# Half of the outer sequences dispatched: eight routed segments instead of six, and 16 dense rounds instead of 32

### Which function is being tuned?

```python
x = x + 0.5 * ffn(layernorm(x))           # each token: its best 2 of 8 experts
x = x + mixer(layernorm(x))               # 9 gates, values shifted along the sequence
x = x + 0.5 * ffn(layernorm(x))           # the same experts again

def ffn(x):
    logits = tokens @ router_w.T
    topk_vals, topk_idx = top_k(logits, 2)
    weights = softmax(topk_vals)
    h = gelu(einsum('td,edf->etf', tokens, w1))      # 128 -> 256
    out_all = einsum('etf,efd->etd', h, w2)          # 256 -> 128
    output = sum(weights * out_all at topk_idx)

def mixer(x):
    v = x @ value_W.T
    gates = sigmoid(x @ gate_W.T)                    # 9 of them
    out = sum over 9 shifts of roll(v, -s) * gate
    return layernorm(out) * gamma + beta
```

### What does the change do?

The first half of pass 0 and the first half of pass 7 stay dense, in 8 rounds each. The second halves become routed segments of their own: 15 tiles (8 of rows, 7 of padding) in 8 steps. There are now eight routed segments with 88 steps of two tiles where there were six with 72. Three more steps without tiles stand behind every segment; the tables may place routing and mixer work there. Steps are numbered through (`step_of`), and all tables, the order of VectorE's calls and the order of GpSimd's moves are new. Four of the closing dense rounds stand behind the last segment, four are placed in steps 86 to 103.

```diff
-    TILES = TOPK * TPS + E - 1
-    PAIRS = (TILES + 1) // 2
-    NSEG = 2 * BATCH - 1
-    TAIL = NSEG
-    NG = (NSEG - 1) * PAIRS
-    NDENSE = 2 * E
+    ROUTES = 2 * BATCH
+    EXTRA = 3
+    LAST = ROUTES - 1
+    NDENSE = E
...
-    RANK_AT = {(1, 6): 3, (2, 7): 4, (4, 1): 5, (5, 4): 6}
+    RANK_AT = {-8: 0, -4: 1, 3: 2, 14: 3, 47: 4, 59: 5, 77: 6, 88: 7}
...
-    ROUNDS_AT = {(6, 6): 1, (6, 10): 1, (6, 11): 1}
+    ROUNDS_AT = {86: 1, 98: 1, 101: 1, 103: 1}
...
-    MOVES = [("to", 1), ("to", 2), ("to", 3), ("beta", 0), ("from", 1), ("beta", 1), ("to", 4), ("from", 2), ("from", 3), ("to", 5), ("beta", 3), ("beta", 2), ("from", 4), ("to", 6), ("from", 5), ("from", 6)]
+    MOVES = [("to", 0), ("to", 1), ("to", 2), ("from", 0), ("to", 3), ("from", 1), ("beta", 0), ("beta", 1), ("from", 2), ("to", 4), ("beta", 2), ("from", 3), ("to", 5), ("beta", 3), ("from", 4), ("to", 6), ("from", 5), ("to", 7), ("from", 6), ("from", 7)]
...
+    def parts_of(r):
+
+        return (1,) if r in (0, LAST) else (0, 1)
+
+    def tiles_in(r):
+        return TOPK * HT * len(parts_of(r)) + E - 1
...
+    def step_of(G):
+
+        return G + EXTRA * place_of(G)[0]
...
             for G in range(NW):
                 load_w1(G)
-            load_rows(1)
+            load_rows(0)
...
+            for r in range(ROUTES):
+                turn_rows(FIRST[r])
+                turn_rows(FIRST[r] + 1)
+                up(FIRST[r])
+                for G in range(FIRST[r], FIRST[r + 1]):
+                    p = step_of(G)
+                    if p in ROUTE_AT:
+                        turn_norm(*ROUTE_AT[p])
+                    if G + 2 < FIRST[r + 1]:
                         turn_rows(G + 2)
+                    if G + 1 < FIRST[r + 1]:
                         up(G + 1)
+                    if G > FIRST[r]:
                         down(G - 1)
+                    extras(p)
+                down(FIRST[r + 1] - 1)
+                for p in extra_steps(r):
+                    if p in ROUTE_AT:
+                        turn_norm(*ROUTE_AT[p])
+                    extras(p)
```

More of the change, by code:

```diff
@@ new lines, in macaron_program @@
+    RANK_AT = {-8: 0, -4: 1, 3: 2, 14: 3, 47: 4, 59: 5, 77: 6, 88: 7}
+    MIXW_AT = {-3: 0, -2: 2, 1: 1}
+    NORM2_AT = {23: 0, 42: 1, 49: 2, 66: 3}
+    MIXED_AT = {34: 0, 52: 1, 68: 2, 81: 3}
+    UNITS_AT = {}
+    UNITS_AT[0] = {23: 1, 24: 1, 25: 7, 26: 3, 27: 1, 28: 3, 29: 3, 30: 1}
+    UNITS_AT[1] = {42: 3, 43: 3, 44: 3, 45: 3, 46: 3, 47: 1, 48: 3, 49: 1}
+    UNITS_AT[2] = {52: 2, 54: 5, 55: 7, 56: 4, 57: 1, 58: 1}
+    UNITS_AT[3] = {67: 4, 68: 5, 69: 1, 70: 4, 72: 1, 73: 2, 75: 2, 76: 1}
@@ new lines, in tiles_in, with pairs_in, extra_steps @@
+    def tiles_in(r):
+        return TOPK * HT * len(parts_of(r)) + E - 1
+    def pairs_in(r):
+        return (tiles_in(r) + 1) // 2
+    FIRST = [sum(pairs_in(i) for i in range(r)) for r in range(ROUTES + 1)]
+    PAIRS, TILES, NG = max(pairs_in(r) for r in range(ROUTES)), max(tiles_in(r) for r in range(ROUTES)), FIRST[ROUTES]
+    assert all(pairs_in(r) % NY == 0 for r in range(ROUTES))
+    def step_of(G):
+        return G + EXTRA * place_of(G)[0]
+    def extra_steps(r):
+        return range(FIRST[r + 1] + EXTRA * r, FIRST[r + 1] + EXTRA * (r + 1))
@@ new lines, in place_of, with tiles_of, chunk, use_of @@
+    def place_of(G):
+        r = max(i for i in range(ROUTES) if FIRST[i] <= G)
+        return r, G - FIRST[r]
+    def tiles_of(G):
+        r, q = place_of(G)
+        return 2 if q < pairs_in(r) - 1 or tiles_in(r) % 2 == 0 else 1
+    def chunk(r):
+        return 2 * pairs_in(r) // CHUNKS
+    def use_of(r):
+        return r // 2
+    def seq_of(r):
+        return r % BATCH
+    def scattered(r):
+        return 16 * TOPK * HT * sum(len(parts_of(i)) for i in range(r % 2, r + 1, 2))
+    def gathered(r, h):
+        return 16 * TOPK * HT * sum(h in parts_of(i) for i in range(r % 2, r + 1, 2))
@@ L67, in units_at, with combined, rounds_at @@
+    def combined(r, h=1):
+        return sum(len(parts_of(i)) for i in range(r)) + parts_of(r).index(h) + 1
+    def units_at(p):
         for s, at in UNITS_AT.items():
-            if (n, q) in at:
-                before = sum(c for k, c in at.items() if k < (n, q))
-                return s, range(before, before + at[n, q])
+            if p in at:
+                before = sum(c for k, c in at.items() if k < p)
+                return s, range(before, before + at[p])
         return 0, range(0)
-    def rounds_at(n, q):
-        before = NDENSE + sum(c for k, c in ROUNDS_AT.items() if k < (n, q))
-        return range(before, before + ROUNDS_AT.get((n, q), 0))
+    def rounds_at(p):
+        before = NDENSE + sum(c for k, c in ROUNDS_AT.items() if k < p)
+        return range(before, before + ROUNDS_AT.get(p, 0))
@@ L184, in macaron_program @@
         s_w, s_rt, s_mixw, s_gb = (sem(f"{k}_in") for k in ("weights", "router", "mix_weights", "gamma_beta"))
-        s_zeros, s_xs0 = sem("zeros_ready"), [sem(f"xs_cleared_{k}") for k in range(2)]
+        s_zeros, s_xs0 = sem("zeros_ready"), [sem(f"xs_cleared_{k}") for k in ("0", "1", "0_rest", "1_rest")]
+        NZ, NZ_ALL = tiles_in(0) // 4 + 1, -(-TILES // 4)
         s_clear, s_ident, s_const = sem("consts_cleared"), sem("ident_ready"), sem("dve_consts_ready")
@@ L206, in x_seq, with turn_extras @@
             return x_res[:, b * TPS:(b + 1) * TPS, :]
+        def turn_extras(p):
+            keys = []
+            if p in MIXW_AT:
+                keys.append(("mixw", MIXW_AT[p]))
+            if p in MIXED_AT:
+                keys += [("mixed", MIXED_AT[p], k) for k in range(2)]
+            if p in NORM2_AT:
+                keys += [("norm2", NORM2_AT[p], k) for k in range(2)]
+            return keys
         def turn_uses():
             keys = [("router", 0), ("route", 0, 0), ("route", 0, 1)]
[L211 to L225, removed]
+            for p in range(-NDENSE, 0):
+                if p in ROUTE_AT:
+                    keys.append(("route", *ROUTE_AT[p]))
+                if p in MIXW_AT:
+                    keys.append(("mixw", MIXW_AT[p]))
@@ L226, in turn_uses, with product_extras @@
             return {key: i for i, key in enumerate(keys)}
+        def product_extras(p):
+            s, units = units_at(p)
+            return [("mix", s, i) for i in units] + [("dense", i, k) for i in rounds_at(p) for k in range(FH)]
         def product_uses():
             keys = [("dense", i, k) for i in range(NDENSE) for k in range(FH)]
[L230 to L237, removed]
+            for r in range(ROUTES):
+                keys.append(("up", FIRST[r]))
+                for G in range(FIRST[r], FIRST[r + 1]):
+                    if G + 1 < FIRST[r + 1]:
+                        keys.append(("up", G + 1))
+                    keys += product_extras(step_of(G))
+                for p in extra_steps(r):
+                    keys += product_extras(p)
@@ L242, in down_uses @@
             keys = [("dense", i) for i in range(NDENSE)]
[L243 to L248, removed]
+            for r in range(ROUTES):
+                for G in range(FIRST[r], FIRST[r + 1]):
+                    if G > FIRST[r]:
+                        keys.append(("down", G - 1))
+                    keys += [("dense", i - 1) for i in rounds_at(step_of(G)) if i > NDENSE]
+                keys.append(("down", FIRST[r + 1] - 1))
+                keys += [("dense", i - 1) for p in extra_steps(r) for i in rounds_at(p) if i > NDENSE]
             keys += [("dense", i - 1) for i in LATE if i > NDENSE] + [("dense", 2 * NDENSE - 1)]
@@ L266, in _, with clear @@
         def _(sp):
[L267 to L271, removed]
+            def clear(k, chunks):
+                for c in chunks:
+                    w = min(4, TILES - 4 * c)
+                    sp.dma_start(xs_tiles[k][:, 4 * c:4 * c + w, :],
+                                 zeros[:, 0:w * W].rearrange("p (n d) -> p n d", d=W)).then_inc(s_xs0[k if c < NZ else 2 + k], 16)
             def load_x(b):
@@ L284, in _ @@
             sp.wait_ge(s_zeros, 1)
-            clear(1)
+            clear(0, range(NZ))
+            clear(1, range(NZ_ALL))
             load_x(2)
-            clear(0)
             load_x(3)
+            clear(0, range(NZ, NZ_ALL))
             sp.dma_start(mix_raw[:, 0:1, :], value_W.rearrange("(u e) d -> e u d", e=P)).then_inc(s_mixw, 16)
@@ L316, in store_y @@
                 n, q = place_of(G)
-                if n >= 3 and q == 0:
-                    sp.wait_ge(s_comb, 2 * (n - 2))
+                if n >= 2 and q == 0:
+                    sp.wait_ge(s_comb, combined(n - 2))
                 sp.wait_ge(s_yread, G + 2)
@@ L321, in store_y, with store_out @@
                 sp.dma_start(ys_tiles[n % 2][:, 2 * q:2 * q + t, :], y_tiles[:, 4 * r:4 * r + t, :]).then_inc(s_ystore[r], 16)
[L323 to L331, removed]
+            def store_out(r, h):
+                sp.wait_ge(s_comb, combined(r, h))
```

(217 more changed lines are left out.)

193 lines of the change are left out of this document (63 added, 130 removed).

### Where does the old version spend its time?

One profiled execution on the slowest core, in us unless ns is written; L12 is line 12 of the kernel. 1 busy time (PEld: TensorE's weight loads), 2 busy tenths in 40 slices (PEclk: granted clock), 3 DMA queues, 4 the chain that ended last, 5 costly groups with the idle time before them and its releaser, 6 DMA issues. The chain is left out here.

```text
span 435.3 us, 8770 instructions
## 1 busy us (share of the span) xinstructions
PE 380.3 (87%) x2333; PEld 297.7 (68%) x2333; DVE 287.0 (66%) x1054; ACT 213.1 (49%) x486; POOL 195.8 (45%) x204
## 2 busy tenths in 40 slices
PE   2999999999998489999669997869987499999996
PEld 1687787858757477487667757648666487877775
DVE  7956846876697655984985889866797913133533
ACT  2343344476565256667426664626763155533331
POOL 0004721750377720477726776118776057137300
PEclk9999999999999899999959999869998599999999
DMA  7995661334767954345783444873532967331300
GB/s 229 208 214 109 154 188 26 105 109 122 208 183 167 242 156 106 109 130 166 207 251 92 114 137 134 193 209 107 161 108 76 245 188 200 96 86 50 102 2 24
DMA packets 82958, 62.14 MB, mean 143 GB/s; under 512 B 6744, under 2 KB 79328, under 8 KB 82912
## 3 DMA queue, kind: packets, MB, share of 16 engines
q1 hardware_dynamic: 76192, 46.84, 41.9%
q0 software_dynamic: 6720, 14.74, 12.5%
HBM read 38.94 MB, written 20.52 MB: 137 GB/s over the span
## 5 line engine op out<-in xcount | busy, mean ns | idle before, releaser
L1032 POOL DMA_INDIRECT xs<-xn,slot x96 | 96.7, 1008 | 108.7 <-issue 64.1
L1044 POOL DMA_INDIRECT g<-ys,slot x96 | 94.1, 980 | 82.2 <-issue 82.2
L398 PE MATMUL ps_u<-xT,w1s 128*128 128x128 f32 x552 | 80.9, 293 | 6.9 <-ACT xT L558 4.0
L574 ACT ACTIVATE hT<-ps_u 128x512 f32<-128x512 f32 x72 | 41.7, 580 | 79.7 <-PE ps_d L408 66.3
L398 PEld LDWEIGHTS ps_u<-xT,w1s 128*128 128x128 f32 x552 | 74.1, 208 | 9.7 <-ACT xT L558 5.1
L408 PE MATMUL ps_d<-w2s,hT 128*128 x552 | 77.0, 284 | 0.1
L464 PE MATMUL ps_u<-xm,mixT 128*128 128x512 f32 x160 | 73.0, 595 | 1.3 <-ACT xm L558 1.3
L408 PEld LDWEIGHTS ps_d<-w2s,hT 128*128 128x128 f32 x552 | 71.1, 200 | 2.9 <-issue 2.9
L494 PEld LDWEIGHTS ps_d<-w2s,hd 128*128 128x128 f32 x512 | 61.9, 192 | 14.4 <-issue 14.4
L830 DVE SCALAR_TENSOR_TENSOR x_res<-ps_d,w_all,x_res 128x128 f32<-128x128 f32 x128 | 36.0, 343 | 52.9 <-PE ps_d L494 52.6
L639 ACT ACTIVATE hd<-ps_u 128x512 f32<-128x512 f32 x64 | 38.2, 597 | 56.3 <-PE ps_u L483 56.3
(11 more groups left out here) (99 smaller groups left out, 307.0 us busy)
## 6 DMA issues: line engine op xcount, KB each, us to landing
w1s<-in_L_ffn_w_dram SPq DMA_DIRECT2D x138, 128.0 KB
ys<-y SPq DMA_DIRECT2D x30, 256.0 KB, 2.8
xg<-xs SPq DMA_DIRECT2D x6, 774.0 KB, 5.3
xg<-xs SPq DMA_DIRECT2D x6, 709.5 KB, 6.8
xs<-zeros SPq DMA_DIRECT2D x10, 258.0 KB, 7.9
x_res<-beta_b POOLq DMA_DIRECT2D x4, 512.0 KB, 6.5
out_dram<-x_res SPq DMA_DIRECT2D x8, 256.0 KB, 2.3
x_res<-in_L_attn_x_dram SPq DMA_DIRECT2D x3, 512.0 KB, 9.1
```

The lines of the kernel that those rows point to most:

```text
L398: i = pe.matmul(bank[:, c:c + P], w1s[:, G % NW, t, k * P:(k + 1) * P], xT[:, G % 2, t * P:(t + 1) * P], start=True, stop=True)
L574: act.activation(hT[:, G % 2, 0:w, :, :], ps_u[:, n % NU, 0:w * FF], ACT.Gelu).then_inc(s_uread, 1)
L1032: pool.indirect_dma_start(out=xs[n % 2], out_offset=bass.IndirectOffsetOnAxis(ap=slot[:, n % RING, k, j:j + 1], axis=0), in_=xn[:, n % 2, ...
L1044: pool.indirect_dma_start(out=g[:, n % 2, k, j, :], out_offset=None, in_=ys[n % 2], in_offset=bass.IndirectOffsetOnAxis(ap=slot[:, n % RIN ...
```

### What were the times without the change?

| What | Value |
|---|---|
| Median of three runs | 441.86 us (438.59 to 442.35) |
| Profiled execution, time | 437.01 us |
| Profiled execution, span | 435.3 us |
| TensorE busy | 380.3 us, 87% of the span |
| VectorE busy | 287.0 us, 66% |
| ScalarE busy | 213.1 us, 49% |
| GpSimd busy | 195.8 us, 45% |
| Mean granted TensorE clock | 0.952 |
| Mean DMA rate | 143 GB/s |

### Faster or slower?

The edit cost 7.0% of the run time.

The changed kernel takes 468.65 us (467.15 to 469.87), the kernel before 442.11 us in the same runs. The ratio is 1.070, 95% interval 1.066 to 1.074: slower by 7%.

A forecast was written before the change was run, and what follows sets the result against it. TensorE, busy for 87% of the span where the change acts, was taken to set the pace. Terms of -62 + 41 + 8 + 3 - 4 = -14 us gave 428 us, range 413 to 444 us.

The forecast's parts named there:

- Net 21 us less TensorE work.: Dense rounds against dispatched tiles: 16 fewer rounds remove 62.2 us of TensorE work, 30 more tiles add 40.9 us.
- All on the path that sets the end as long as the new tiles are fed.: TensorE, whole kernel: the net 21 us of work saved shortens the time if the short segments' tiles are fed.
- the sum's terms for waiting, +8, +3 and -4 us: TensorE waits: +8 us before the first tile, +3 us at two more seams, -4 us for normalised sequences.
- TensorE stands for about 8 us before the first tile.: Opening: eight dense rounds end near 50 us, while rows queue behind weight loads taking 12.65 us; wait about 8 us.
- The waits for a normalised sequence should shrink a little, since steps with other work now stand at the seams.: Seams between segments: TensorE's waits for normalised sequences, 12.9 us in three pieces, shrink a little; -4 us in the sum.
- The seams: Two more seams from the short segments cost one or two microseconds each, +3 us in the sum.
- The way to the other side: GpSimd's 32 more transfers and later ranking make three or four seams wait 8 to 10 us: about 450 us; slower, 0.14.

### Why was the prediction wrong?

The forecast was 428 us, range 413 to 444, faster by over 1% with a chance of 0.72. Measured were 468.65 us, 7% slower.

**The main cause.** Dispatching half of the first sequence, with the schedule built around it, takes away half of the opening stretch in which TensorE had long work that waited for nobody, and puts a chain in its place: place, scatter, load, work, gather, mix. In the kernel before, the first segment's rows leave the SP queue at 59.37 us, while dense rounds keep TensorE busy until 78 us; in the changed kernel they leave at 56.34 us, the dense rounds are over at 51.4 us, and TensorE stands for 13.1 us. The mixer's first gate comes at 134 us instead of 93, so that less mixing is done when pass 3 begins at 183 us in both kernels, and the stretch from there to pass 6 takes 196 us instead of 159. With the first pass dense again, on the schedule that belonged to it, and the last pass left as changed, the kernel takes 435.11 us (ratio to the kernel before 0.991, 0.985 to 0.998) instead of 468.65. With only the last pass dense again it takes 472.88 us (1.077, 1.069 to 1.085). So the front half and its schedule cost the whole loss and about 1% more, and the last half gains about 1%. The loss is idle TensorE time, 55.0 us before and 96.4 us after.

**What the front's loss is made of.** Three parts were taken out one after another. Issuing the first segment's rows ahead of other loads in the SP queue gave back 2.1% of the time (459.14 us). Letting VectorE place pass 4 before it waits for pass 2's gathered rows gave back 1.8% (461.12 us); the kernel before already has that order, so this part comes from the new schedule and is not a price of dispatching. Together they gave 451.83 us, so within the noise they are two waits on one path. Leaving out half of GpSimd's scatters and gathers brought that to 441.14 us, another 2.3%, while the same cut in the kernel before changed nothing measurable (ratio 0.998, 0.994 to 1.001). The time of these transfers was hidden before and is on the path now. What is left, about 1.3% to the kernel before with the same cut, was not taken apart; the longest wait still seen there is the one for pass 7's normalised rows, 13.9 us.

Point by point:

- *"Net 21 us less TensorE work."* The direction held, the size did not: busy time fell by 11.3 us. The dense lines gave back 124.4 - 65.7 = 58.7 us, forecast 62.2; the tiles' lines added 230.4 - 188.2 = 42.2 us, forecast 40.9. The other lines, for which the forecast had no term, cost 5.2 us more, 2.0 of them in the mixer's products. A dense round now costs (34.0 + 31.7) / 16 = 4.11 us instead of 3.89. The granted clock averaged 0.920 instead of 0.952. In the 5.5 us after the 13.1 us wait it was 0.50, the lower of its two levels, 1.2 and 2.4 GHz, and eight products took 1.92 us there, where eight took 1.06 us from 72 us on, at 0.98. So part of the idle time also makes the work behind it dearer.
- *"All on the path that sets the end as long as the new tiles are fed."* This is the step that failed, and with it the sum's terms for waiting, +8, +3 and -4 us: they allow 7 us of new idle time, and the runs show 41.4 us. Work on a busy engine was counted as time on the path. The eight dense rounds that went at the opening, 31 us of work, were cover for routing, scatters and loads that ended only 3 us sooner without them.
- *"TensorE stands for about 8 us before the first tile."* Right in kind, small in size: it stood 13.1 us. The eight weight loads took 14.91 us to issue, the rows left at 56.34 us and the tile came at 64.5 us. About 9 us of it are on the path, by the run that issued the rows earlier.
- *"The waits for a normalised sequence should shrink a little, since steps with other work now stand at the seams."* They grew from 12.9 to 16.3 us. The empty steps hold routing that itself waits: pass 7's normalised rows are asked for in such a step before pass 6 begins, and TensorE waits there for 13.9 us in one piece. Pass 6's own rows were hardly earlier: TensorE waited 1.26 us more for them, where the kernel before waited 5.47 us at this place.
- *The seams, "one or two microseconds each" for two more.* Waits for tiles to be turned and copied, mostly at the start and the end of a segment, grew from 4.0 + 2.0 to 9.4 + 5.8 us.
- *The way to the other side* named GpSimd's 32 more transfers of about 1.27 us in one queue, with no mixing work to hide them, and priced it at 450 us. The mechanism was right, as the runs with half of the transfers show, and the price, 8 us above the kernel before, is near the 10.7 us that this cut gave back. It was given too small a chance, and the other two parts of the loss were not in it. The Trainium skill, page "Perfetto Trace Analysis", section "What 'DMA-bound' means", lists an issuing engine's sequencer whose track is solid DMA slices as one of the bounds. In the changed kernel GpSimd's track is busy for 49% of the span, without a gap over 0.6 us for at most 50 us (83.5 to 134.0 us); in the kernel before, where the cut gave nothing, such stretches reach 43 us. So the track's density alone does not tell the two apart here.

The idea that the late mixer of sequence 0 alone holds the later passes (first gate at 134 us instead of 93) was not borne out, and not fully tested. Pulling the mixer and pass 4's placing forward, in the kernel with the earlier rows and the earlier placing, moved the first gate by only 3 us and made the kernel slower (461.01 against 451.83 us): the scatter of pass 4 then stood ahead of the gather of pass 2, which ended at 232 us instead of 205, and TensorE waited 12.09 us for the sequence behind it. How much a wholly new order of the queue could win back was not tried.

### What carries over to other kernels?

Before replacing plain work by less work that needs preparation, list what runs under the plain work: if it covers a chain (routing, scatter, load) that is as long after the change as before, the saving turns into waiting. The same trade can be right at one end and wrong at the other: at the end of this kernel the half dispatched there gained about 1%, at the start, with the schedule built around it, it cost about 8%. That the preparation had other work to hide behind at the end is the likely reason and was not tested by itself. An in-order queue at half load can hold part of a kernel's time, and cutting its transfers in half, in both kernels, shows whether they do. When a change brings a new order of work with it, run the parts of the old order that can be kept: here one move in VectorE's order was worth 1.8%.

### What did the runs show of the hardware?

- One indirect transfer of 128 rows keeps GpSimd for about 0.96 us (scatter) or 0.94 us (gather) at the median of the changed kernel, with 0.30 us between two, so that 16 of them take 20 us. Single ones took up to 3.2 us.
- Eight weight loads of 128 KB took 14.91 us to issue on the SP queue at the start of the changed kernel, 1.86 us each, while the DMA engines' busy share was 0.56; four of them took 4.83 us, 1.21 us each, at a share that the profile gives as 1.17, in the kernel that left gamma's and beta's loads for later. So busier DMA engines did not go with slower issue here; what held the eight was not found.
- After a wait of 13.1 us TensorE was granted 0.50 of its clock, the level of 1.2 GHz, for the next 5.5 us, and 0.98 in the 10 us from 70 us on, in which it was busy for 9.92 us.
